# Another order of units in a loop over batches and in its last batches

**Profile.** The page is one execution under the profiler, slowest core; times in us unless marked ns, Lnnn a source line. Parts: engine busy times, 40 slices in busy tenths (PEclk is TensorE's granted clock), DMA queues, the critical chain, the costliest instruction groups (busy, mean ns, idle before and its releaser), DMA issues.

```text
span 1141.3 us, 16279 instructions
## 1 busy us (share of the span) xinstructions
PE 1039.4 (91%) x6110; PEld 569.4 (50%) x6110; DVE 680.0 (60%) x1290; ACT 322.9 (28%) x446; POOL 485.7 (43%) x468
## 2 busy tenths in 40 slices
PE   7988889999999999999998898785999999999586
PEld 6965544554454554545544434334655555554232
DVE  3431463778878787787788576463444444444366
ACT  3420023224133322232241331342333333333121
POOL 1100013625655666647556626345245445455100
PEclk9997999999999999999999898896999999999799
DMA  6892079589590580652501215426899999983898
GB/s 236 302 379 92 1 270 372 191 296 327 186 335 19 195 307 34 242 226 82 200 1 67 105 57 199 173 95 236 297 368 334 380 362 342 375 313 139 318 408 335
DMA packets 93785, 262.28 MB, mean 230 GB/s; under 512 B 10623, under 2 KB 10751, under 8 KB 92944
## 3 DMA queue, kind: packets, MB, share of 16 engines
q1 hardware_dynamic: 43920, 146.18, 35.3%
q10 hardware_dynamic: 31872, 63.97, 15.1%
q0 software_dynamic: 17920, 51.15, 11.6%
HBM read 129.91 MB, written 139.72 MB: 236 GB/s over the span
## 4 chain that ended last, share of the span: by engine, by line
PE 73%; DMA 6%; POOL 6%; DVE 5%; issue 5%; ACT 2%; another core or an unknown queue 2%; SPq 0%; POOLq 0%; ACTq 0%; DVEq 0%
PE banks L1191 16%; PE banks L1199 10%; PE banks L1681 10%; PE banks L1667 6%; PE banks L1692 6%; DMA e_eo<-y_d 5%; PE banks L1329 5%; PE banks L1289 5%; PE banks L1347 3%; POOL t_psum L708 3%; POOL xs_d L720 2%; PE banks L1213 2%; DVE t_nmx L1001 2%; ACT t_probs L796 1%
## 5 line engine op out<-in xcount | busy, mean ns | idle before, releaser
L1536 POOL DMA_INDIRECT y_d<-e_eo,e_ids x128 | 124.8, 975 | 146.3 <-DVE e_eo L1617 116.2
L1001 DVE TENSOR_REDUCE t_nmx<-banks 128x4 f32<-128x2048 f32 x64 | 146.4, 2288 | 48.1 <-PE banks L1289 47.4
L708 POOL TENSOR_TENSOR t_psum<-t_psum,t_probs 128x512 f32<-128x512 f32 x112 | 140.3, 1285 | 73.4 <-ACT t_probs L796 71.7
L796 ACT ACTIVATE t_probs<-banks 128x2048 f32<-128x2048 f32 x56 | 105.2, 1878 | 145.4 <-PE banks L1332 138.3
L720 POOL DMA_INDIRECT xs_d<-r_norm,r_xaddr x96 | 97.2, 1012 | 26.5 <-issue 25.9
L680 POOL TENSOR_TENSOR f_rstd<-f_veps,mhalf 128x2 f32<-128x2 f32 x24 | 16.9, 705 | 203.8 <-DVE f_veps L902 203.8
L1289 PE MATMUL banks<-b_key,b_qry 32*128 32x512 f32 x512 | 75.0, 655 | 22.7 <-DVE t_nmx L1001 15.7
L1329 PE MATMUL banks<-b_qry,b_key 32*128 32x512 f32 x512 | 74.0, 648 | 14.0 <-ACT t_probs L796 7.4
L1667 PE MATMUL banks<-ident,e_xg 128*128 128x128 f32 x512 | 72.3, 286 | 7.7 <-DMA e_xg<-xs_d 7.6
L708 POOL TENSOR_TENSOR t_psum<-t_probs,t_probs 128x512 f32<-128x512 f32 x56 | 71.5, 1312 | 7.0 <-ACT t_probs L796 6.5
L1667 PEld LDWEIGHTS banks<-ident,e_xg 128*128 128x128 f32 x512 | 56.4, 144 | 32.7 <-issue 31.2
(11 more groups left out here) (217 smaller groups left out, 1649.7 us busy)
## 6 DMA issues: line engine op xcount, KB each, us to landing
xs_d<-zero ACTq DMA_DIRECT2D x32, 1056.0 KB, 9.9
e_xg<-xs_d SPq DMA_DIRECT2D x32, 1056.0 KB
y_d<-zero ACTq DMA_DIRECT2D x24, 1024.0 KB
e_xg<-y_d SPq DMA_DIRECT2D x16, 768.0 KB, 15.1
e_eo<-y_d SPq DMA_DIRECT2D x16, 768.0 KB, 14.3
wo<-in_wud SPq DMA_DIRECT2D x8, 768.0 KB
wupT<-in_wud SPq DMA_DIRECT2D x8, 768.0 KB
wdnT<-in_wud SPq DMA_DIRECT2D x8, 768.0 KB
```

The lines of the kernel that those rows point to most:

```text
L708: ins = g_.tensor_tensor(psum0[:, q, :], first[:, q, :], probs[s % NP][:, q, :], ALU.add)
L796: A(probs[s % NP][:, :, :], quad[:, :, :], ACT.Exp, scale=SCALE1).then_inc(W["exp_ok"], 1)
L1001: V.tensor_reduce(nmx[g][:, m, :], quad[:, :, :], axis=AX.X, op=ALU.max, negate=True).then_inc(W["mx_ok"], 1)
L1536: g_.indirect_dma_start(out=y_d, out_offset=bass.IndirectOffsetOnAxis(ap=ids[:, HC * p + n:HC * p + n + 1], axis=0), in_=eo[u][:, n, :], i ...
```

**Timings so far.**

| | before |
|---|---|
| time, median of 3 runs | 1143.71 us (1142.77 to 1144.54) |
| profiled execution: its time / its span | 1143.81 us / 1141.3 us |
| granted TensorE clock, mean | 0.966 |
| TensorE busy | 1039.4 us (91%) |
| VectorE / ScalarE / GpSimd busy | 680.0 / 322.9 / 485.7 us |
| round of the loop on the chain of waits (from 331.56 to 410.10 and 488.63, the same unit) | 78.5 us |
| idle of TensorE in that round: ahead of scores, for VectorE's maximum / ahead of shifted scores, for the exponential | 1.4 us, once / 1.0 us, once |
| both halves of `F.out` in a round | 1.98 us |
| TensorE busy from 603 to 700 us, at a granted clock of 0.93 | 83.37 us of 97 us |
| last batch's first scores (`L.S0`) start | 686.11 us |
| first transpose of the experts on the chain | 796.58 us |

**Task.**

```python
# layer 0: gated attention (A is summed over the batch), then a dense FFN
x = x + tanh(g_xattn[0]) * xattn0(layernorm(x), ctx, ctx, ...)
x = x + tanh(g_ffn[0]) * ffn0(layernorm(x), W_up, W_down, W_gate, W_expert)
# layer 1, attention: q, k, v (8, 256, 512), 8 heads over the row axis
qk = einsum('bdm,bdn->bmn', qh, kh) / sqrt(32)          # 64 heads of 512 x 512
ret = einsum('bmn,bcn->bcm', softmax(qk, -1), vh)
x = x + tanh(g_xattn[1]) * ret
# layer 1, FFN: a shared expert and 64 experts, 6 for each token
shared = silu(g_s) * y_s @ w_shared_down                 # y_s, g_s = split(x @ w_shared_up)
scores = sigmoid(x @ w_gate);  _, idx = top_k(scores, 6)
# ... each token's row to 6 slots of 256 per expert, expert FFN, back, weighted sum
x = x + tanh(g_ffn[1]) * (shared + routed)
```

**Change tried.** Both name lists are replaced; no unit changes what it computes, only the place at which each engine meets it. In `ORDER`, `R.x0` (the first quarter of the row sends) has lag 2 in place of 3, and `T.sum1a`, `T.sum1b` have lag 1 in place of 2 (they move to the end of the round before). In `ENDING`, the shared-expert products `L.up0` to `L.up7` move: four stood among `L.S0` to `L.S7`, one before `L.pos0`, three behind `L.pos1`; now all stand behind `L.V7`, and six behind `L.pos1` on TensorE. The first lines of `ENDING`, left out here, are the sixth round of `ORDER` with batch numbers.

```diff
 ORDER = [(u.split("+")[0], int(u.split("+")[1])) for u in """
-F.out0+0 T.sum1a+2 T.Q7+2 F.stats+0 F.out1+0 T.V4+2 T.sum1b+2 T.S0+1 T.V5+2 F.norm+0 T.cT+1 T.S1+1 F.gateA+0 T.sum1c+2 F.turnA+0 T.S2+1
-T.A1+2 T.add0+2 T.V6+2 T.V7+2 T.Z1+2 F.turnB+0 F.gateB+0 T.S3+1 T.P0+1 T.add1+2 R.acc+2 R.x0+3 R.stats+2 F.x1a+0 T.S4+1 R.x1+3
-T.M0+1 R.norm+2 F.x1b+0 T.Q0+1 R.turnA+2 F.stats2+0 R.turnB+2 R.keep+2 F.next+0 R.x2+3 T.Q1+1 T.sum0a+1 R.gates+2 F.turn2A+0 F.norm2+0
- F.turn2B+0 T.S5+1 R.x3+3 T.V0+1 F.logits+0 T.V1+1 F.best+0 T.S6+1 F.upA+0 R.sigmoid+2 T.S7+1 T.P1+1 F.upB+0 R.hot+2
-T.Q2+1 F.weight+0 T.M1+1 F.expert0+0 F.keys+0 T.Q3+1 F.expert1+0 R.pos+2 R.slots+2 R.places+2 T.Q4+1 T.sum0b+1 T.sum0c+1 F.down0+0 T.Q5+1
-F.down1+0 T.V2+1 T.Q6+1 F.stats3+0 F.norm3+0 T.A0+1 T.Z0+1 T.V3+1
+F.out0+0 F.stats+0 T.add0+2 T.Q7+2 T.sum1c+2 F.out1+0 T.S0+1 T.V4+2 T.V5+2 T.V6+2 F.norm+0 R.x1+3 T.V7+2 T.S1+1 F.turnA+0 F.gateA+0 T.add1+2
+T.cT+1 T.S2+1 T.Z1+2 F.turnB+0 R.acc+2 T.A1+2 F.gateB+0 T.S3+1 T.P0+1 R.x2+3 R.stats+2 F.x1a+0 T.S4+1 R.norm+2 T.M0+1 F.x1b+0 T.Q0+1
+F.stats2+0 F.keys+0 R.turnA+2 R.turnB+2 T.sum0a+1 T.Q1+1 T.V0+1 R.gates+2 F.norm2+0 F.turn2A+0 F.turn2B+0 T.V1+1 R.keep+2 R.x3+3 T.sum0b+1
+T.S5+1 R.sigmoid+2 F.upA+0 T.S6+1 F.logits+0 F.best+0 F.weight+0 F.expert0+0 T.S7+1 T.P1+1 F.next+0 R.hot+2 T.sum0c+1 F.upB+0 T.Q2+1 R.x0+2
+F.expert1+0 T.Q3+1 R.pos+2 R.slots+2 T.M1+1 R.places+2 F.down0+0 T.Q4+1 F.down1+0 F.stats3+0 T.Q5+1 T.Z0+1 T.V2+1 F.norm3+0 T.V3+1 T.Q6+1
+T.sum1a+1 T.sum1b+1 T.A0+1
 """.split()]
 STEPS = 6
 ENDING = [(u.split("/")[0], int(u.split("/")[1])) for u in """
...
-F.down1/6 T.V2/5 T.Q6/5 F.stats3/6 F.norm3/6 T.A0/5 T.Z0/5 T.V3/5 F.out0/7 T.sum1a/5 T.Q7/5 F.out1/7 T.V4/5 T.sum1b/5 F.stats/7 T.S0/6
-T.V5/5 F.norm/7 T.S1/6 T.sum1c/5 T.A1/5 T.add0/5 T.V6/5 F.turnA/7 T.V7/5 T.Z1/5 T.S2/6 T.add1/5 R.x0/4 F.gateA/7 F.turnB/7 T.cT/6
-R.stats/5 T.S3/6 F.gateB/7 T.P0/6 T.S4/6 F.x1a/7 R.norm/5 T.M0/6 T.S5/6 F.x1b/7 F.keys/7 R.turnA/5 F.stats2/7 R.x1/4 R.turnB/5
-T.Q0/6 R.gates/5 T.Q1/6 F.next/7 R.x2/4 T.V0/6 F.turn2A/7 F.norm2/7 F.turn2B/7 R.x3/4 T.Q2/6 R.sigmoid/5 T.sum0a/6 T.V1/6 F.logits/7
-F.best/7 F.weight/7 T.S6/6 R.keep/5 F.upA/7 F.expert0/7 T.S7/6 T.P1/6 F.upB/7 T.Q3/6 T.M1/6 R.hot/5 F.down0/7 T.Q4/6 R.slots/5 T.sum0b/6
-R.pos/5 R.places/5 F.expert1/7 T.Q5/6 F.down1/7 T.Q6/6 T.V2/6 L.load/7 T.V3/6 T.sum0c/6 T.Z0/6 F.stats3/7 F.norm3/7 R.x0/5 T.A0/6
-T.sum1a/6 T.sum1b/6 T.Q7/6 L.S0/7 T.V4/6 T.sum1c/6 T.V5/6 T.add0/6 T.V6/6 L.S1/7 L.S2/7 L.up0/7 L.S3/7 L.P0/7 T.V7/6 T.add1/6
-T.cT/7 T.Z1/6 L.S4/7 T.A1/6 R.acc/5 L.up1/7 L.S5/7 L.up2/7 R.stats/6 L.S6/7 L.up3/7 R.norm/6 L.S7/7 L.M0/7 R.x1/5 R.x2/5 R.turnA/6
-R.x3/5 L.P1/7 R.turnB/6 L.Q0/7 R.gates/6 R.sigmoid/6 R.hot/6 R.slots/6 L.A0/7 L.M1/7 R.places/6 L.Q1/7 L.V0/7
-L.add0/7 R.acc/6 L.Q2/7 L.stats0/7 R.keep/6 L.V1/7 R.x0/6 L.Q3/7 L.norm0/7 L.V2/7 R.x1/6 L.A1/7 L.Q4/7 L.add1/7 L.sigmoid0/7 L.stats1/7
-R.x2/6 L.hot0/7 R.x3/6 R.pos/6 L.V3/7 L.Q5/7 L.V4/7 L.norm1/7 L.Q6/7 L.V5/7 L.Q7/7 L.rows0/7 L.rows1/7 L.V6/7 L.V7/7 L.turn0/7
-L.slots0/7 L.gates0/7 L.up4/7 L.pos0/7 L.places0/7 L.turn1/7 L.sigmoid1/7 L.hot1/7 L.gates1/7 L.pos1/7 L.slots1/7
- L.up5/7 L.up6/7 L.places1/7 L.up7/7
...
+T.sum1a/5 T.sum1b/5 T.A0/5 F.out0/7 F.stats/7 T.add0/5 T.Q7/5 F.out1/7 T.sum1c/5 T.S0/6 T.V4/5 T.V5/5 T.V6/5 F.norm/7 T.S1/6 F.turnA/7
+T.V7/5 F.turnB/7 T.add1/5 T.S2/6 T.Z1/5 T.A1/5 F.gateA/7 T.S3/6 T.P0/6 F.gateB/7 T.S4/6 R.stats/5 R.x0/4 T.M0/6 T.cT/6 F.x1a/7 T.S5/6
+F.x1b/7 T.Q0/6 R.turnA/5 R.turnB/5 T.V0/6 T.Q1/6 R.gates/5 R.norm/5 F.stats2/7 F.turn2A/7 F.turn2B/7 F.norm2/7 T.V1/6 T.S6/6 F.upA/7 T.S7/6
+F.upB/7 T.sum0a/6 T.P1/6 T.Q2/6 R.sigmoid/5 T.M1/6 F.best/7 F.weight/7 F.logits/7 R.hot/5 F.expert0/7 T.sum0b/6 R.x1/4 T.Q3/6 F.down0/7
+T.Q4/6 T.sum0c/6 F.expert1/7 R.keep/5 F.keys/7 T.Q5/6 F.down1/7 T.Q6/6 R.x2/4 F.stats3/7 R.x3/4 R.acc/5 T.V2/6 T.V3/6 T.Z0/6 F.norm3/7
+T.A0/6 T.sum1a/6 T.Q7/6 T.add0/6 T.sum1b/6 L.S0/7 T.V4/6 L.S1/7 T.V5/6 L.S2/7 L.S3/7 L.S4/7 T.Z1/6 T.V6/6 R.pos/5 L.P0/7 L.S5/7 T.A1/6
+T.sum1c/6 R.slots/5 T.add1/6 L.M0/7 T.V7/6 L.load/7 L.Q0/7 L.Q1/7 L.Q2/7 R.stats/6 R.norm/6 R.places/5 R.turnA/6 L.S6/7 T.cT/7 R.x0/5
+R.turnB/6 L.V0/7 L.S7/7 R.gates/6 R.acc/6 L.V1/7 R.sigmoid/6 F.next/7 L.Q3/7 L.V2/7 R.x1/5 L.M1/7 L.V3/7 L.P1/7 L.Q4/7 R.x2/5 L.Q5/7 R.hot/6
+R.pos/6 L.A0/7 R.keep/6 L.V4/7 L.Q6/7 L.V5/7 L.Q7/7 L.V6/7 R.x3/5 L.add0/7 R.x0/6 L.V7/7 L.turn0/7 L.gates0/7 R.slots/6 R.places/6
+L.stats0/7 L.norm0/7 L.up0/7 L.pos0/7 L.A1/7 R.x1/6 L.add1/7 L.turn1/7 L.gates1/7 L.sigmoid0/7 L.up1/7 L.stats1/7 R.x2/6 L.pos1/7 R.x3/6
+L.hot0/7 L.norm1/7 L.up2/7 L.up3/7 L.up4/7 L.slots0/7 L.up5/7 L.places0/7 L.rows0/7 L.up6/7 L.sigmoid1/7 L.rows1/7 L.hot1/7 L.up7/7
+L.slots1/7 L.places1/7
 """.split()]
```

More of the change, by code:

```diff
@@ L440 @@
 ENDING = [(u.split("/")[0], int(u.split("/")[1])) for u in """
[L441 to L444, removed]
@@ L445 @@
-T.Q2/5 F.weight/6 T.M1/5 F.expert0/6 F.keys/6 T.Q3/5 F.expert1/6 R.pos/4 R.slots/4 R.places/4 T.Q4/5 T.sum0b/5 T.sum0c/5 F.down0/6 T.Q5/5
-F.down1/6 T.V2/5 T.Q6/5 F.stats3/6 F.norm3/6 T.A0/5 T.Z0/5 T.V3/5 F.out0/7 T.sum1a/5 T.Q7/5 F.out1/7 T.V4/5 T.sum1b/5 F.stats/7 T.S0/6
-T.V5/5 F.norm/7 T.S1/6 T.sum1c/5 T.A1/5 T.add0/5 T.V6/5 F.turnA/7 T.V7/5 T.Z1/5 T.S2/6 T.add1/5 R.x0/4 F.gateA/7 F.turnB/7 T.cT/6
-R.stats/5 T.S3/6 F.gateB/7 T.P0/6 T.S4/6 F.x1a/7 R.norm/5 T.M0/6 T.S5/6 F.x1b/7 F.keys/7 R.turnA/5 F.stats2/7 R.x1/4 R.turnB/5
@@ L457 @@
-L.slots0/7 L.gates0/7 L.up4/7 L.pos0/7 L.places0/7 L.turn1/7 L.sigmoid1/7 L.hot1/7 L.gates1/7 L.pos1/7 L.slots1/7
- L.up5/7 L.up6/7 L.places1/7 L.up7/7
+F.out0/6 F.stats/6 T.add0/4 T.Q7/4 T.sum1c/4 F.out1/6 T.S0/5 T.V4/4 T.V5/4 T.V6/4 F.norm/6 R.x1/3 T.V7/4 T.S1/5 F.turnA/6 F.gateA/6 T.add1/4
+T.cT/5 T.S2/5 T.Z1/4 F.turnB/6 R.acc/4 T.A1/4 F.gateB/6 T.S3/5 T.P0/5 R.x2/3 R.stats/4 F.x1a/6 T.S4/5 R.norm/4 T.M0/5 F.x1b/6 T.Q0/5
+F.stats2/6 F.keys/6 R.turnA/4 R.turnB/4 T.sum0a/5 T.Q1/5 T.V0/5 R.gates/4 F.norm2/6 F.turn2A/6 F.turn2B/6 T.V1/5 R.keep/4 R.x3/3 T.sum0b/5
@@ new lines @@
+T.S5/5 R.sigmoid/4 F.upA/6 T.S6/5 F.logits/6 F.best/6 F.weight/6 F.expert0/6 T.S7/5 T.P1/5 F.next/6 R.hot/4 T.sum0c/5 F.upB/6 T.Q2/5
+F.expert1/6 T.Q3/5 R.pos/4 R.slots/4 T.M1/5 R.places/4 F.down0/6 T.Q4/5 F.down1/6 F.stats3/6 T.Q5/5 T.Z0/5 T.V2/5 F.norm3/6 T.V3/5 T.Q6/5
+T.sum1a/5 T.sum1b/5 T.A0/5 F.out0/7 F.stats/7 T.add0/5 T.Q7/5 F.out1/7 T.sum1c/5 T.S0/6 T.V4/5 T.V5/5 T.V6/5 F.norm/7 T.S1/6 F.turnA/7
+T.V7/5 F.turnB/7 T.add1/5 T.S2/6 T.Z1/5 T.A1/5 F.gateA/7 T.S3/6 T.P0/6 F.gateB/7 T.S4/6 R.stats/5 R.x0/4 T.M0/6 T.cT/6 F.x1a/7 T.S5/6
```

**Predicted.** TensorE was taken to set the loop's time, busy 76.09 of a 78 us window. 1143.7 + 4 (loop) - 9.5 (last ladder) + 1 (products as fill) - 4 (idle regained) = 1135 us, range 1125 to 1148.

**After the run.** Slower: a run takes 2.1% more time than it did.

| | before | after |
|---|---|---|
| time, median | 1143.6 us (1139.1 to 1145.35, 10 runs) | 1168.57 us (1159.92 to 1171.13, 9 runs) |
| ratio to before, 95% interval | | 1.0211 (1.0185 to 1.0238) |
| profiled execution: its time / its span | 1143.81 / 1141.3 us | 1165.5 / 1163.7 us |
| granted TensorE clock, mean | 0.966 | 0.957 |
| TensorE busy | 1039.4 us | 1049.5 us |

A forecast was written before the change was run, and what follows sets the result against it.

The forecast's parts named there:

- Six products fill the wait for the experts' rows, for 1 us: Behind the last slot product: six products of 3.7 us, 22 us, fit a 20.7 us data wait, costing 1 us.
- The last batch's ladder without its four products takes 63 us in place of 72.6: Last batch: bare ladder 52 us, some 63 with hand-overs and other units, so 9 to 10 us less.
- The loop loses 0.8 us a round, 4 us in all: Steady loop: two new gaps and one closed gap make 0.8 us more a round, 4 us over five rounds.
- The gaps that were forecast: Loop, behind the scores of the seventh and eighth exponential: two new gaps of about 1 us.
- The old gap of 1.4 us: Steady loop: one existing gap of about 1.4 us was expected to close.
- The batch ahead of the last regains 4 us: From 603 to 700 us TensorE is idle for 13.6 us, of which 4 were counted as regained.
- The strongest way to the other side: Loop loses 2 us a round, VectorE's and GpSimd's units stretch the ladder back: 1152 us; slower by over 0.2% given 0.22.

**Why the prediction was wrong.**

Forecast were 1135 us with a chance of 0.68 for faster; measured were 1168.57, above even the 1152 us given for the other side. The main cause of the loss is two placements of the new order. Six shared-expert products stand behind the last slot product (the last of TensorE's small products that give the rows their expert slots): with four of the eight put back into the last batch's ladder (its chain of scores, maxima and exponentials), one ahead of the slot products, and three left at the end, the kernel took 1151.6 us, 17.0 less. And the first three row sends of batch 0 stand a round earlier, where GpSimd waits for zero fills: with them alone moved back it took 1159.3 us, 9.3 less. With both undone it took 1144.5, 1.0016 (0.999 to 1.0043) of before.

- **Six products fill the wait for the experts' rows, for 1 us.** This step failed worst: the leg from the last slot product to the experts grew by 14.6 us, from 20.7 to 35.3. The count left out what stands behind the products. ScalarE must copy the last one, load a table and do eight SiLUs, which VectorE multiplies, before the two can evict the experts' first transposes: from the last product's end at 814.1 to the chain's next transposes at 820.4 it is 6.3 us. The count also took the products at 3.7 us each, but they run under a train of 18 row sends: TensorE issued single matmuls with up to 1.6 us of idle ahead of each from 793 to 799 us, and then worked at the lower clock for a while (granted 0.63 from 799 to 806 us), so six products took 28.9 us, not 22. In four kernels with three products at the end (before, and three variants) the leg was 20.7 to 21.3 us; in the four with six it was 31.3 to 36.7.
- **The last batch's ladder without its four products takes 63 us in place of 72.6.** It took 75.5. The products did leave it, but no time went with them: ScalarE stood still for 12.2 us under a train of twelve sends, 7.6 of them behind the end of the product that it reads. With those twelve sends left out the ladder took 68.9 us, so even then 63 was too short: six of its sixteen score steps ran at the lower clock (2.09 us in place of 1.14), with 0.5 to 2.4 us of idle ahead of each, and the sum had taken all at 1.14. The filler had cost nothing: with four products back in the ladder it took 75.1 us, at a granted clock of 0.93 in place of 0.77.
- **The loop loses 0.8 us a round, 4 us in all.** It lost 1.3 us in two rounds of the trace and 3.0 in one where the granted clock fell, 5.5 in three rounds: the size came near by luck, the reason was wrong. The gaps that were forecast, behind the scores of the seventh and eighth exponential, hardly exist: one half of `F.out`, the product of layer 0's attention with its values, takes 2.05 us, longer than the exponential's 1.88; the prediction, and the row that it took this from, had 1.98 us for both halves. The old gap of 1.4 us did not close. The time is lost where the next scores wait for VectorE: 2.1 us for the maximum, before 1.4, and 0.9 us more for the norms. VectorE is late because the first normalisation of the next batch's queries took 5.2 us beside four additions of GpSimd, before 1.6. That happened in the four rounds where the new order puts three row sends on GpSimd just ahead of the reciprocal root that this normalisation needs. With the sends of batch 0 moved back, the round that lost them had 1.48 us there and lasted 77.9 us.
- **The 8.7 us in one round were in no step.** The forecast had no term for the row sends, whose first quarter goes out a round earlier in the new order. The sends of batch 0 wait for the last of 32 zero fills (landed at 279.4 us), and the reciprocal root of the next batch's queries stands behind them on GpSimd. That could be seen in the kernel; TensorE waited 8.0 us for it, of which the slow normalisation is by estimate 3.6 (5.1 us less 1.5).
- **The batch ahead of the last regains 4 us.** It regained 6.4 (91.2 to 84.9 us): the direction was right, the size too small. TensorE's idle time in it fell from 11.2 to 7.1 us, the 4 that were counted; the rest is its busy time, 80.0 to 77.7 us, at a granted clock of 1.00 in place of 0.96.
- **The strongest way to the other side**, 1152 us, had the loop lose 2 us a round and GpSimd's and VectorE's units stretch the ladder to its old length. The ladder did come out at its old length and beyond, in part through GpSimd's sends; but it did not name the leg behind it, which cost most.

Open is how the halves interact: the new loop with the old order of the last two batches took 9.2 us more than before, the old loop with the new order of these batches 7.5 more, the whole change 25.0.

**What to carry to other kernels.**

Before a filler is moved into a wait, follow what hangs behind the filler as well as the wait's length: here the wait was 20.7 us and six products should have overrun it by 1 us, but they ran slower than counted, and the copy, table load and activation behind the last of them stood ahead of the next stage's evictions. In an engine that works in order, look at each unit moved earlier for a one-time condition of its first batch (here a fill that had not landed): it stops everything queued behind it, also what has nothing to do with it. A filler that costs nothing where it stands can still earn its place: here it kept TensorE's clock up. And long trains of row sends from GpSimd were no free background here: put waits beside them, not work that the end needs.

**What the runs showed of the hardware.**

A long train of GpSimd's indirect row sends (one each 1.28 us, 128 rows of 2.1 KB) held ScalarE beyond what it waited for in the program. In after it stood still for 12.2 us under 12 sends (the product that it reads ended after 4.6 of them) and for 14.1 us under 18; before the change for 1.7 and 3.1 us under 9 sends, for 5.2 us under another 9 and for 7.9 us under 18. The two of after, and the 5.2 and 7.9 us of before, ended 1.6 to 2.8 us behind the train; others ended inside one. With the 12 sends left out the first standstill of after is gone. Under the two trains of after TensorE issued matmuls with up to 1.6 us of idle ahead of each and no wait that the profile shows. Up to the experts, in the eight kernels profiled, every standstill of this kind begins in a train of nine sends or more, except one that begins among six sends 1.4 us behind a train of twelve; under three or six sends by themselves there is none.

How the sends do it was not tried. The profile's list of DMA queues has instruction queues (47 packets, 0.77 MB on one; 26 packets, 0.21 MB on the other), so code comes over DMA as the rows do; that a block of code comes late in a train is only argued. The Trainium skill (Runtime: NRT & Kernel Launch, section Instruction fetch mechanics) says that each sequencer fetches its code in 16 KiB blocks through a DMA queue of its own, mostly hidden. The 0.77 MB in 47 packets agree with that size, the packets of the other queue are half of it. But the trace of after does not show late code: in the first standstill one instruction packet is recorded, between 740 and 744 us, in the second one between 788 and 792, and none from 796 to 804, where ScalarE goes on at 800.0.

A normalisation on VectorE (128 by 512 elements of fp32) beside four additions of GpSimd took 5.1 to 5.2 us and ended with them in four rounds of after, and 1.5 to 1.6 us beside the same additions before. The long form appears in all six kernels with the new loop and in neither with the old one. Why it took turns with the additions in one case and stood behind all four in the other was not tried.
